# Edge tiles of a graph kernel: four neighbouring edges per partition instead of 125 edges apart

**Profile.** One profiled execution on the slowest core, in us unless ns is written; L12 is line 12 of the kernel. 1 busy time (PEld: TensorE's weight loads), 2 busy tenths in 40 slices (PEclk: granted clock), 3 DMA queues, 4 the chain that ended last, 5 costly groups with the idle time before them and its releaser, 6 DMA issues.

```text
span 1754.3 us, 27335 instructions
## 1 busy us (share of the span) xinstructions
PE 1363.2 (78%) x6282; PEld 853.2 (49%) x6282; DVE 1254.6 (72%) x3418; ACT 946.1 (54%) x3701; POOL 930.1 (53%) x892
## 2 busy tenths in 40 slices
PE   1666677377777777777769999999995988888985
PEld 1656566366666666666634554555542333333332
DVE  5777777677888888777747878878773565656664
ACT  1666666388888888888835555555551111221111
POOL 7554544666667766766332323223203466566664
PEclk9888888588888888888879999999996899999998
DMA  4345443355555555555322323233222122222221
GB/s 107 74 92 97 88 92 79 76 149 150 152 151 153 150 152 151 150 151 150 118 75 82 99 84 99 86 91 98 85 75 71 52 60 63 63 68 67 52 68 40
DMA packets 182962, 173.73 MB, mean 99 GB/s; under 512 B 45477, under 2 KB 150416, under 8 KB 182914
## 3 DMA queue, kind: packets, MB, share of 16 engines
q1 hardware_dynamic: 136514, 140.98, 28.1%
q0 software_dynamic: 46400, 32.22, 8.7%
HBM read 96.00 MB, written 77.05 MB: 99 GB/s over the span
## 4 chain that ended last, share of the span: by engine, by line
PE 44%; DVE 17%; issue 12%; ACT 11%; DMA 8%; POOL 4%; SPq 3%; DVEq 1%; POOLq 0%; ACTq 0%
PE bank L1015 18%; PE bank L874 7%; PE bank L890 6%; PE bank L1018 5%; DMA et5b<-in_et 5%; PE bank L879 4%; ACT sq_d L717 3%; DMA gat<-tab,nowidx 3%; POOL out L683 2%; ACT ne L726 2%; ACT nd L726 2%; POOL gat L652 2%; DVE st_d L1123 2%; ACT fd L738 2%; PE bank L884 1%
## 5 line engine op out<-in xcount | busy, mean ns | idle before, releaser
L1015 PE MATMUL bank<-scaled,wt 128*128 128x500 f32 x800 | 427.1, 627 | 17.0 <-DVE scaled L1349 17.0
L874 PE MATMUL bank<-ident,nd 125*128 125x125 f32 x1200 | 235.4, 332 | 198.3 <-DVE nd L1144 177.4
L534 POOL DMA_INDIRECT gat<-in_x,nowidx x200 | 255.3, 1276 | 137.4 <-DVE x1e L1311 84.8
L1349 DVE TENSOR_TENSOR scaled<-fe,bank 128x500 f32<-128x500 f32 x400 | 259.6, 670 | 75.1 <-PE bank L1018 60.3
L652 POOL DMA_INDIRECT gat<-tab,nowidx x200 | 243.8, 1219 | 91.9 <-issue 47.0
L874 PEld LDWEIGHTS bank<-ident,nd 125*128 125x128 f32 x1200 | 162.8, 169 | 249.3 <-DVE nd L1144 135.4
L717 ACT ACTIVATE sq_d<-bank 125x128 bf16<-125x128 f32 x800 | 208.5, 274 | 136.4 <-PE bank L890 136.4
L726 ACT ACTIVATE nd<-xin,mv_d 125x128 f32<-125x128 f32 x400 | 163.9, 482 | 107.0 <-DVE mv_d L1139 107.0
L738 ACT ACTIVATE fd<-bank,ln 128x500 f32<-128x500 f32 x200 | 151.8, 759 | 74.6 <-PE bank L874 72.8
L1149 DVE SCALAR_TENSOR_TENSOR zd<-fd 128x500 f32<-128x500 f32 x200 | 135.0, 675 | 73.4 <-ACT fd L738 72.8
L683 POOL DMA_INDIRECT out<-x1b,nowout x100 | 121.7, 1217 | 116.0 <-issue 109.7
(11 more groups left out here) (153 smaller groups left out, 2439.1 us busy)
## 6 DMA issues: line engine op xcount, KB each, us to landing
xin<-in_x SPq DMA_DIRECT2D x100, 250.0 KB
out<-outr SPq DMA_DIRECT2D x100, 250.0 KB
tab<-ne SPq DMA_DIRECT2D x50, 250.0 KB
tab<-ye SPq DMA_DIRECT2D x50, 250.0 KB
own_dram<-fo SPq DMA_DIRECT2D x50, 250.0 KB, 2.4
own<-own_dram SPq DMA_DIRECT2D x50, 250.0 KB, 5.5
dstb<-in_dst_ext SPq DMA_DIRECT2D x25, 250.5 KB, 4.4
et5b<-in_et SPq DMA_DIRECT2D x25, 250.0 KB, 8.9
```

Of the source, the lines that this page charges most:

```text
L534: pool.indirect_dma_start(out=gat[:, q, j, :], out_offset=None, in_=x, in_offset=bass.IndirectOffsetOnAxis(ap=nowidx[:, q, j:j + 1], axis= ...
L874: t = nc.tensor.transpose(b[:, j * P:(j + 1) * P], rows[:, j, :], ident[0:P, 0:P])
L1015: nc.tensor.matmul(E1[:, 0:GE], wt[:, l, 1 + b, :], scaled[:, b % NS, :], start=(b == 0), stop=(b == B1 - 1)).then_inc(m_mm, 1)
L1349: v.tensor_tensor(scaled[:, b % NS, :], fe[:, q, :], coef_bank[b % NQ][:, 0:GE], ALU.mult).then_inc(m_sc, 1)
```

**Old kernel.**

- time, median of 3 runs: 1761.52 us (1754.12 to 1762.76)
- profiled execution: 1756.17 us, span 1754.3 us
- busy, whole span: TensorE 78%, VectorE 72%, ScalarE 54%, GpSimd 53%
- 0 to 45 us (start): TensorE busy 9.31 us, VectorE 26.10, DMA share 0.41
- 45 to 318 us (stage P): TensorE 179.74, VectorE 197.85, ScalarE 165.96, DMA 0.45
- 340 to 890 us (stage A): TensorE 400.65, VectorE 433.28, ScalarE 468.33, DMA 0.50, 146 GB/s
- 902 to 1317 us (stage B): TensorE 412.20, VectorE 325.73, DMA 0.30, granted clock 0.99
- 1343 to 1754 us (stage C): TensorE 343.24, VectorE 245.75, GpSimd 243.56, DMA 0.22
- DMA packets: 182,962, of which 150,416 under 2 KB and 45,477 under 512 B

**Reference program.**

```python
h = relu(layernorm(x))
# layer 0: per relation r of 5 (4 are kept), a mean over the edges of r that end in a node
x = x + concat_r(segment_sum((h @ Ws[r] + bs[r])[src] * (type5 == r), dst) / clip(deg_r, 1))[:, :128]
h = relu(layernorm(x))
# two relational layers, 16 relations as combinations of 8 bases
def rgcn(x, weight, comp, root, bias):
    W = einsum('rb,bio->rio', comp, weight)
    m = einsum('ni,rio->nro', x, W)[src, type16] / max(cnt(type16, dst), 1)
    return segment_sum(m, dst) + x @ root + bias
for l in 1, 2:
    h = leaky_relu(layernorm(rgcn(h, ...)) * g + b, 0.1)
out = x + h
```

**Patch.** Partition p of tile t now holds edge 4p + t of its group, so that a partition's four rows of a group lie side by side in the DRAM tables, and a store or load moves them as one piece of 2 KB instead of four of 512 B. Tiles are therefore turned into columns in tile order, while the scans still need edge order. The matrix products that feed a scan write their PSUM output with a step of four elements; the counting product is written with a step of 125; the sum after a scan reads the scan's result with a step of four; and the turn back in stage A loads its weights with a step of four. The node numbers are no longer loaded by row, transposed and cast: GpSimd's queue loads them straight into the index tiles, and VectorE waits for them near the start.

```diff
         def rows_of(t, r0, i):
-            return t[bass.ds(i * GE + r0, GE), :].rearrange("(t p) f -> p t f", p=P)
+            return t[bass.ds(i * GE + r0, GE), :].rearrange("(p t) f -> p t f", p=P)
+        def tiles(ap):
+            return ap.rearrange("c (t p) -> c t p", p=P)
+        def in_tiles(ap):
+            return ap.rearrange("c (p t) -> c t p", p=P)
+        def in_edges(ap):
+            return ap.rearrange("c (t p) -> c p t", p=P)
+        def edges_of(ap):
+            return ap.rearrange("c (p t) -> c p t", p=P)
...
-            sp.dma_start(raw[:, SRC_, :], src.rearrange("(t p) -> t p", p=P)).then_inc(ld_idx, 16)
-            sp.dma_start(raw[:, DST_, :], dst_ext[1:1 + E].rearrange("(t p) -> t p", p=P)).then_inc(ld_idx, 16)
-            sp.dma_start(raw[:, OUT_, :], dst_ext[2:2 + E].rearrange("(t p) -> t p", p=P)).then_inc(ld_idx, 16)
...
+            def edge_ints(t):
+                return t.rearrange("(g p t) -> p g t", p=P, t=TG)
+            pool.dma_start(gidx[:, :, 0:TG], edge_ints(src)).then_inc(idx_ready, 16)
+            pool.dma_start(gidx[:, :, TG:2 * TG], edge_ints(dst_ext[1:1 + E])).then_inc(idx_ready, 16)
+            pool.dma_start(nextd[:, :, :], edge_ints(dst_ext[2:2 + E])).then_inc(idx_ready, 16)
             pool.wait_ge(dve_const, 1)
...
-            pe.wait_ge(idx_split, 1)
-            for m in range(3):
-                t = nc.tensor.transpose(E1[0:P, m * 128:m * 128 + NT], turn[:, m, :],
-                                        ident[0:NT, 0:NT])
-            t.then_inc(idx_turned, 1)
...
-            def turn_back(b, cols):
+            def turn_back(b, cols, by_edge=False):
                 for j in range(TG):
-                    t = nc.tensor.transpose(b[0:P, j * D:(j + 1) * D], cols[:, j * P:(j + 1) * P], ident[:, :])
+                    c = cols[:, j:GE:TG] if by_edge else cols[:, j * P:(j + 1) * P]
+                    t = nc.tensor.transpose(b[0:P, j * D:(j + 1) * D], c, ident[:, :])
...
-                    nc.tensor.matmul(E2[:, 0:GE], w0t[:, :], fe[:, 0, :], start=True, stop=True).then_inc(s_m0, 1)
+                    nc.tensor.matmul(in_tiles(E2[:, 0:GE]), w0t[:, :], tiles(fe[:, 0, :]), start=True, stop=True
+                                     ).then_inc(s_m0, 1)
...
-                    turn_back(E2, agg[:, 0, :]).then_inc(agg_T, 1)
+                    turn_back(E2, agg[:, 0, :], by_edge=True).then_inc(agg_T, 1)
...
-                        nc.tensor.matmul(E1[:, 0:GE], wt[:, l, 1 + b, :], scaled[:, b % NS, :],
+                        nc.tensor.matmul(in_tiles(E1[:, 0:GE]), wt[:, l, 1 + b, :], tiles(scaled[:, b % NS, :]),
                                          start=(b == 0), stop=(b == B1 - 1)).then_inc(m_mm, 1)
...
-            dve.wait_ge(ld_idx, 48)
-            own_step(v.tensor_copy(rawf[:, :, :], raw[:, :, :]))
-            v.tensor_copy(turn[:, 0:2, :], rawf[:, 0:2, :])
-            own_step(v.tensor_tensor(lastf[:, :], rawf[:, DST_, :], rawf[:, OUT_, :], ALU.is_equal))
...
+            dve.wait_ge(idx_ready, 48)
+            own_step(v.tensor_tensor(lastf[:, :, :], gidx[:, :, TG:2 * TG], nextd[:, :, :], ALU.is_equal))
+            v.scalar_tensor_tensor(tidx[:, :, 0:TG], lastf[:, :, :], float(1 << 20), gidx[:, :, TG:2 * TG],
+                                   ALU.mult, ALU.add).then_inc(idx_split, 1)
+            dve.wait_ge(pool_const, 1)
...
-                        v.scalar_tensor_tensor(prodc[:, :], hotc[:, :], runs[:, :], runc[:, :], ALU.max, ALU.mult
+                        v.scalar_tensor_tensor(in_edges(prodc), edges_of(hotc), runs[:, :], edges_of(runc), ALU.max, ALU.mult
                                                ).then_inc(cnt_prods, 1)
...
-                    v.scalar_tensor_tensor(total[:, :], E2[:, 0:GE], bcol[:, l:l + 1], agg[:, q, :],
-                                           ALU.add, ALU.add).then_inc(m_sum, 1)
+                    v.scalar_tensor_tensor(tiles(total[:, :]), tiles(E2[:, 0:GE]), bcol[:, l:l + 1],
+                                           in_tiles(agg[:, q, :]), ALU.add, ALU.add).then_inc(m_sum, 1)
```

More of the change, by code:

```diff
@@ L47 @@
 NX = 4
-SRC_, DST_, OUT_ = 0, 1, 2
 def gnn_kernel(nc, x, src, dst_ext, dst_both, et_both, et5, w0, b0, v1, comp1, root1, bias1, g1, be1,
@@ L101, in gnn_kernel @@
         take = sb("take", [128, 2 + BLK + 2 * B1])
[L104 to L107, removed]
+        lastf = sb("lastf", [P, NG, TG])
+        nextd = sb("nextd", [P, NG, TG], I32)
         gidx = sb("gidx", [P, NG, 2 * TG], I32)
@@ L178, in gnn_kernel @@
         rows4 = lambda b: b[0:P, :].rearrange("p (t f) -> p t f", f=D)
-        ld_idx, ld_w = sem("ld_idx"), sem("ld_w")
+        ld_w = sem("ld_w")
         ld_cnt = [sem("ld_cnt0"), sem("ld_cnt1")]
@@ L185, in gnn_kernel @@
         w_ready = sem("w_ready")
-        idx_split, idx_turned, idx_ready = sem("idx_split"), sem("idx_turned"), sem("idx_ready")
+        idx_split, idx_ready = sem("idx_split"), sem("idx_ready")
         cnt_hot, cnt_run, cnt_prods, cnt_summed, cnt_saved, cnt_carry = (
@@ L193, in gnn_kernel @@
         looked = [sem("looked0"), sem("looked1")]
-        slots_ready, dests_ready = sem("slots_ready"), sem("dests_ready")
+        slots_ready = sem("slots_ready")
         d_x = [sem(f"d_x{r}") for r in range(NX)]
@@ L510, in _ @@
             exact = dict(allow_small_or_imprecise_dtypes=True)
-            nc.gpsimd.iota(slotno[:, :], [[P, NT]], base=E, channel_multiplier=1, **exact)
-            nc.gpsimd.iota(tidx[:, :, TG:2 * TG], [[TG * P, NG], [P, TG]], base=0, channel_multiplier=1)
+            nc.gpsimd.iota(slotno[:, :], [[GE, NG], [1, TG]], base=E, channel_multiplier=TG, **exact)
+            nc.gpsimd.iota(tidx[:, :, TG:2 * TG], [[GE, NG], [1, TG]], base=0, channel_multiplier=TG)
             nc.gpsimd.iota(relno[:, :], [[0, 1]], base=0, channel_multiplier=1, **exact)
@@ L544, in next_sources @@
                 reuse(pool, g_d[q], 64 * k)
-                pool.wait_ge(idx_ready, 1)
+                pool.wait_ge(idx_ready, 48)
                 next_indices(gidx, i, q, 2 * TG)
@@ L568, in next_rows @@
                     pool.wait_ge(row_stored, 64 * (i - 1))
-                pool.wait_ge(dests_ready, 1)
+                pool.wait_ge(idx_split, 1)
                 nc.gpsimd.tensor_copy(nowrow[:, q, :], column(tidx, i)).then_inc(row_now, 1)
```

**Estimate beforehand.** It took TensorE's chain of products to bound the middle and last stages, with gathers in the last, and a TensorE, ScalarE and VectorE chain the edge stage. 1761.5 + 15 + 4 - 7 = 1,774 us, range 1,742 to 1,850.

**After the run.** Run time went up by 1.8%.

The changed kernel took 1792.68 us (median of 4 runs, 1785.48 to 1798.46) against 1762.14 us for the kernel before on the same chip. The ratio is 1.0176, with a 95% interval of 1.0141 to 1.0211. The profiled execution of the changed kernel took 1798.46 us (span 1796.7), that of before 1756.17 (span 1754.3), so the two traces lie 42 us apart where the medians lie 30.5 apart.

The account below looks back on a forecast made before the run.

Parts of the forecast that it names:

- Direction and place: At the start, VectorE waits for all 16-byte index pieces; slower by over 0.5% given chance 0.55.
- Size of the start: At the start, index pieces land near 33 us, so the path begins at about 37 instead of 22 us: +15.
- The bound by GpSimd's writing: At the start, if GpSimd's 10 ns a piece bounds the index load: near 94 us, kernel near 1,835 us.
- Strided products on TensorE: 8 product pairs in each of 50 groups, half as slow again: about 200 us added, 1,960 in all; chance one in six.
- Strided VectorE work: Strided VectorE writes, counted together with strided weight loads: some 4 us added.
- Store landings and stage C's gathers: Two exposed landings, 4 to 5 us less; roughly 25 last-stage gathers, perhaps 0.1 to 0.2 us less each; 7 us off.

Follow-up runs that it names:

- another kernel that kept the stride: Stage C's output scatter put back in the old order, against the kernel with turned start, straight sum, straight counting product and 512-byte pieces; 0.9909 of before.

**Why the prediction was right in direction and short in size.**

The main cause of the measured loss is the load of the node numbers, which put off the centring of the weights from 22.3 to 53.2 us. With this load alone put back to whole rows that TensorE turns, and everything else as changed, the kernel took 0.999 of the time before (0.9964 to 1.0015), where the full change took 1.0176 (1.0141 to 1.0211). That run changed the queue and the size of the pieces together, so which of the two makes the load slow is not shown.

- **Direction and place: right.** The prediction said slower, 1,774 us in a range of 1,742 to 1,850, because VectorE would wait at the start for index pieces of 16 bytes. It took 1792.7 us, and VectorE stood idle for 44 us until the last of them landed.
- **Size of the start: too small by half.** The prediction spread 9,375 pieces at 53 ns each over 16 DMA engines, put the landing near 33 us, and so counted +15 us. The last load landed at about 48.5 us, and the centring of the weights began at 53.2 instead of 22.3 us, +31. The step that failed is that the pieces would pass through the 16 engines without a pause: each load took 14.2 to 17.5 us from issue to landing, and GpSimd issued the next only about when the one before had landed. The engines' time was even less than counted, 17.7 us on each of 16 instead of 31. The bound by GpSimd's writing, 10 ns a piece, was too high: it spent 3.8 to 3.9 us on issuing 3,125 pieces, 1.2 ns each.
- **Strided products on TensorE: rightly held unlikely to cost.** A pair took 1.10 us with a step of 16 bytes in PSUM and without. In a kernel with the start and the VectorE accesses put back and with pieces of 512 bytes, making the products contiguous, which leaves their reordering out, gave 0.9923 of before, against 0.9955 without that step and 0.9909 for another kernel that kept the stride. The Trainium skill (PSUM — Partial Sum Buffer, Specifications (TRN2)) says that any non-contiguous pattern slows matmuls significantly; for these fp32 products the trace does not agree, and the measurement decides.
- **Strided VectorE work: counted as 4 us in all, and missed in place.** The sum after the scan went from 731 to 1101 ns, and in stage B, which TensorE fills from end to end, TensorE waited for it in each group. With the sum read straight, which leaves the reordering out of it, stage B went from 440.8 to 430.6 us and the kernel from 1.0176 to 1.0084 of before.
- **Store landings and stage C's gathers: counted as 7 us gained, and wrong in sign.** The store at the end of stage A left the chain, but other work took 4.80 us in place of its 5.14. The store at the end of stage B landed in 3.97 instead of 4.13 us, and the gathers on stage C's chain took 3.69 us on average against 3.29. The large pieces gave nothing: with 512-byte pieces and the rest as changed, the kernel took 1.0156 (1.0128 to 1.0184), which can't be told from the change. Stage C stayed 6 to 22 us longer in every kernel with the new layout (442.9 to 451.9 us against 430.2 and 436.9). Straight sums, small pieces, the old order of the output scatter, and contiguous products each left it there, so its cause is open; the order of the gathered rows themselves was not put back.
- **Not foreseen: a gain in the counting stage.** It became 14 us shorter in the traces (295.9 to 282.0 us; 304.3 in a second trace of the kernel before), because the scatter of row numbers no longer writes words of 125 neighbouring, sorted edges in one transfer. With that order alone put back in the kernel with the repaired start, the stage took 298.1 instead of 282.5 us, and the kernel 1.0095 instead of 0.999 of before.

That the time came out inside the range was thus in part luck, by cancellation: +31 for the start and +9 for stage B against -14 for the counting stage, with about +17 in stage C that is not explained. That is 42 us between the two traces, and 30.5 between the medians. Against the second trace of before the counting stage gains 22 us and stage C loses 10, and the sum is 28 us.

**What to carry to other kernels.**

A new layout is paid for where its indices are made: count pieces and dependent loads, not bytes, and see whether the issuing queue takes the next load before the last has landed. Whole rows and a turn on TensorE brought the same indices to the same order by 17.9 us instead of 48.5. Larger pieces buy little where no transfer of them ends a wait, and a strided operand should be put on an engine that the stage does not wait for.

**What the hardware showed that was not expected.**

- Three plain loads of 3,125 pieces of 16 bytes from GpSimd's queue ran strictly one after the other, at 14.2 to 17.5 us each, with GpSimd idle for 13.88 and 10.68 us between its issues.
- TensorE wrote fp32 products with a step of 16 bytes in PSUM at the speed of contiguous ones (1.10 us a pair), while its load of weights with the same step in SBUF took 320 instead of 193 ns, and VectorE's three-operand instruction 1101 instead of 731 ns.
- The order of a scatter of 125 words of 4 bytes bore on how fast another queue's loads landed: 5.0 and 5.9 us (medians) with the targets of neighbouring edges, 3.8 and 4.6 us with those of edges four apart.
- In stage C four products of 128x500 behind a gather took 1.70 us at the upper clock level and up to 3.35 at the lower one. They took longer than 1.70 us behind 9 of 11 gathers in the changed kernel, and behind 3 and 5 of 11 in two traces of the kernel before. The length of one gather does not decide which: 3.66 us was followed by 1.70, and 3.26 us by 3.33.
